# Weighing the values of two attention steps together in every second step

**Profiler page.** The page is one execution under the profiler, slowest core; times in us unless marked ns, Lnnn a source line. Parts: engine busy times, 40 slices in busy tenths (PEclk is TensorE's granted clock), DMA queues, the critical chain, the costliest instruction groups (busy, mean ns, idle before and its releaser), DMA issues.

```text
span 767.8 us, 13185 instructions
## 1 busy us (share of the span) xinstructions
PE 682.9 (89%) x4812; PEld 314.4 (41%) x4812; DVE 443.7 (58%) x1225; ACT 542.9 (71%) x660; POOL 273.4 (36%) x544
## 2 busy tenths in 40 slices
PE   0786878999889999999999999998999999999981
PEld 0333322232234554544555454454455545432221
DVE  5662441444246576776665758667675565714747
ACT  2366686989857776766776777685677778789970
POOL 1045367777201532723521163272451217240000
PEclk9889896999989999999999999999999999999995
DMA  3177101352721314242362242324336214116100
GB/s 123 39 218 288 56 0 56 107 167 67 228 91 44 135 49 141 80 160 89 123 204 64 79 135 84 106 80 160 112 111 211 80 48 137 39 60 243 56 1 27
DMA packets 34415, 82.48 MB, mean 107 GB/s; under 512 B 5900, under 2 KB 11155, under 8 KB 34352
## 3 DMA queue, kind: packets, MB, share of 16 engines
q1 hardware_dynamic: 29376, 72.94, 28.7%
q0 software_dynamic: 4544, 8.44, 3.3%
q10 hardware_dynamic: 432, 0.27, 0.2%
HBM read 49.16 MB, written 33.36 MB: 107 GB/s over the span
## 4 chain that ended last, share of the span: by engine, by line
PE 66%; DVE 15%; ACT 8%; DMA 4%; issue 3%; POOL 2%; SPq 2%; POOLq 0%; DVEq 0%
PE ps L1215 24%; PE ps L1204 13%; PE ps L1233 11%; PE ps L1177 8%; ACT ex L555 7%; PE ps L1116 5%; PE ps L1152 3%; PE ps L1190 1%; SPq L341 1%; DMA expert_in<-w_ex 1%; DMA expert_out<-ys_s,y_at 1%; DVE sq L869 1%; DVE qkT L679 1%; DMA xs_s<-expert_in 1%; DVE qkT L681 1%
## 5 line engine op out<-in xcount | busy, mean ns | idle before, releaser
L555 ACT ACTIVATE ex<-ps 128x1024 f32<-128x1024 f32 x512 | 494.1, 1022 | 181.8 <-PE ps L1204 177.4
L1215 PE MATMUL ps<-ex,vaug 128*9 128x512 f32 x2048 | 274.5, 609 | 5.1 <-DVE osb L948 4.5
L1204 PE MATMUL ps<-qst,kst 32*128 32x512 f32 x1024 | 170.1, 504 | 12.5 <-ACT ex L555 9.0
L1204 PEld LDWEIGHTS ps<-qst,kst 32*128 32x128 f32 x1024 | 68.6, 184 | 233.7 <-ACT ex L555 209.2
L477 POOL DMA_INDIRECT expert_out<-ys_s,y_at x78 | 79.0, 1012 | 201.0 <-DVE ys_s L694 183.6
L1233 PE MATMUL ps<-xs_hi,w_hi 128*128 128x256 f32 (+1 forms) x234 | 77.0, 329 | 0.0
L1177 PE MATMUL ps<-w_ex,hT 128*128 128x128 f32 (+1 forms) x468 | 62.6, 283 | 10.8 <-DVE attn L703 8.3
L963 DVE SCALAR_TENSOR_TENSOR ga<-th,ps 128x256 f32<-128x256 f32 (+1 forms) x117 | 48.5, 415 | 40.5 <-ACT th L565 40.0
L457 POOL DMA_INDIRECT expert_in<-xn_rows,slot x64 | 62.8, 982 | 22.8 <-issue 18.9
L1233 PE MATMUL ps<-xs_hi,w_lo 128*128 128x256 f32 (+1 forms) x234 | 65.7, 281 | 0.0
L1233 PE MATMUL ps<-xs_lo,w_hi 128*128 128x256 f32 (+1 forms) x234 | 65.6, 280 | 0.0
(11 more groups left out here) (208 smaller groups left out, 603.4 us busy)
## 6 DMA issues: line engine op xcount, KB each, us to landing
w_ex<-wpack SPq DMA_DIRECT2D x39, 544.0 KB, 3.7
parts<-qkT SPq DMA_DIRECT2D x64, 256.0 KB
kst<-parts SPq DMA_DIRECT2D x12, 512.0 KB, 4.6
qst<-parts SPq DMA_DIRECT2D x12, 512.0 KB, 6.1
xs_s<-expert_in SPq DMA_DIRECT2D x39, 129.0 KB, 3.8
expert_in<-w_ex SPq DMA_DIRECT2D x9, 512.0 KB, 7.5
x_all<-x SPq DMA_DIRECT2D x4, 512.0 KB, 3.4
xn_rows<-expert_out SPq DMA_DIRECT2D x4, 512.0 KB, 6.6
```

The source lines that it names most:

```text
L555: A(ex[:, st % 2, 2 * hp:2 * hp + 2, :], ps[:, 2 * hp:2 * hp + 2, :], ACT.Exp, scale=DH ** -0.5, bias=SHIFT).then_inc(s["exp_done"], 1)
L1204: last = M(ps[:, h, :], kst[n % 2][rows, kb * P:(kb + 1) * P], qst[n % 2][rows, qh * QH:(qh + 1) * QH], start=True, stop=True)
L1215: last = M(bank(O_BANK)[32 * h:32 * h + VA, :], vaug[:, n // GB % 2, kb, at:at + VA], ex[:, st % 2, h, :], start=(kb == 0), stop=(kb == JT ...
```

**Timings so far.**

- median of 3 runs: 767.08 us (766.42 to 770.77)
- profiled execution, its own time: 769.51 us
- profiled execution, span: 767.8 us
- TensorE busy, of the span: 682.9 us (89%)
- ScalarE busy, of the span: 542.9 us (71%)
- VectorE busy, of the span: 443.7 us (58%)
- granted TensorE clock, mean: 0.961 of full speed

**Reference program.**

```python
sc = (-jnp.einsum('bhqi,bhki->bhqk', q[..., :1], k[..., :1]) + jnp.einsum('bhqc,bhkc->bhqk', q[..., 1:], k[..., 1:])) / dh ** 0.5
at = jax.nn.softmax(sc, axis=-1)
out = jnp.einsum('bhqk,bhkc->bhqc', at, vv)
...
x = x + _L0_attn_ref(xn, Wq, Wk, Wv, Wo) + _L0_ffn_ref(xn, w_router, w_gate, w_up, w_down)
```

**Change tried.** Between step 68 (`PAIR0`) and step 222 (`PAIR1`) TensorE weighs nothing in odd steps, and in even steps it weighs the two steps before, one after the other. The exponentials rotate there over three buffers; the third lies in `xn_rows`, whose normalised rows have been scattered to the experts by then. ScalarE waits for that scatter once, at step 68. The load that later reuses `xn_rows` waits until the sums of the eight steps that hold step 222 are complete.

```diff
+PAIR0, PAIR1 = FFN0 + 2, 222
...
+        ex_third = xn_rows[:].rearrange("p t r -> p (t r)")[:, 2 * S:4 * S].rearrange("p (h q) -> p h q", h=HG)
+
+        def ex_of(st):
+
+            k = st % 3 if PAIR0 <= st < PAIR1 else st % 2
+            return ex_third if k == 2 else ex[:, k]
...
+            sp.wait_ge(s["pv_done"], PAIR1 // JT + 1)
...
             def exponents(st, hp):
+                if st == PAIR0:
+                    act.wait_ge(s["scattered"], 16 * TOP * NT)
                 act.wait_ge(s["scores_ready"], 2 * st + hp + 1)
-                A(ex[:, st % 2, 2 * hp:2 * hp + 2, :], ps[:, 2 * hp:2 * hp + 2, :], ACT.Exp,
+                A(ex_of(st)[:, 2 * hp:2 * hp + 2, :], ps[:, 2 * hp:2 * hp + 2, :], ACT.Exp,
...
                     last = M(bank(O_BANK)[32 * h:32 * h + VA, :], vaug[:, n // GB % 2, kb, at:at + VA],
-                             ex[:, st % 2, h, :], start=(kb == 0), stop=(kb == JT - 1))
+                             ex_of(st)[:, h, :], start=(kb == 0), stop=(kb == JT - 1))
...
-                if st:
+                if 0 < st <= PAIR0 or st > PAIR1:
+                    weigh(st - 1)
+                elif st and st % 2 == 0:
+                    weigh(st - 2)
                     weigh(st - 1)
```

**Outcome.** Change in run time: +4.4%.

The changed kernel takes 799.24 us (median of 4 runs, 797.84 to 804.08) against 766.75 us before (4 runs): a ratio of 1.0436, 95% interval 1.0404 to 1.0467, or 32.5 us more.

The account below looks back on a forecast made before the run. The prediction took TensorE, an in-order queue, to bound steps 68 to 221. A mean loss of 0.75 us per four-step cycle over 38.5 cycles gave 29 us, hence 796 us, range 776 to 814.

Parts of the forecast that it names:

- TensorE, an in-order queue, bounds the stretch: Steps 68 to 221: TensorE bounds the kernel at 2.94 us per step; the change removes no work, only moves weighings.
- An odd step can't end before its exponents: Odd steps: the next scores overwrite banks the exponents read, so 0.54, 1.94 and an estimated 0.15 us make 2.63 us.
- The odd step's other work is hidden under its exponents: Odd steps: TensorE's other work there fits within the 2.63 us from scores to next scores.
- The even step keeps its length: Even steps: old length, less 0.25 us for the first half of scores, plus 0.9 us for the second weighing; ScalarE idle.
- The sum: Cycle of four steps: 6.45 and 6.04 us, 12.49 against 11.50, so 0.99 us more; mean 0.75, 29 us over 38.5 cycles.
- the cut for lent work in odd steps: Extra transposes, about half of them in odd steps, are hidden there, so the mean loss per cycle was put at 0.75 us.
- The other side: Paired weighings take 1.5 rather than 1.87 us, lent work vanishes into odd steps: 0.35 us gained per cycle, 754 us; faster 0.09.
- The third buffer adds no work: Third exponentials buffer: no added work, and its wait is long fulfilled at step 68.

**Why the prediction held, and which of its sizes were off.**

The main cause: TensorE's work was spread over all steps, and the change took one of its parts, the weighing (multiplying a step's exponentials with the values), out of every odd step and put it into the even one. Without its weighing an odd step no longer covers its own exponents, and TensorE waits for them, because the next scores overwrite the banks that the exponents read; the weighing then stands in the even step, where ScalarE has nothing to do. The changed kernel took 799.24 us; with half of the odd steps' exponents left out it took 762.37 us, and with as many left out of the even steps 799.69 us. With the third buffer alone the kernel took 765.83 us, and with one weighing in every step, two steps late, and VectorE's copy of the sums moved to suit, 766.61 us, against 766.74 us for the kernel before, timed with them. So neither the buffer nor the lateness costs anything; the pairing does.

Point by point:

- *TensorE, an in-order queue, bounds the stretch, and the change only moves its work.* Held. Its 4812 matmuls are the same, the stretch of 144 steps is 30.15 us longer (423.13 to 453.28 us), and its waits for exponents between 200 and 660 us rose from 1.2 to 19.9 us.
- *An odd step can't end before its exponents: 0.54 us to their start, 1.94 us of them, an estimated 0.15 us to the next scores, 2.63 us in all.* The mechanism held and the estimate was too long: the second half of the next scores started 2.53 us after the odd step's scores, 0.05 us behind the end of the exponents.
- *The odd step's other work is hidden under its exponents.* Held. A cycle is two pairs of an odd and an even step. The long odd step, which holds an expert's last matmuls, fills 2.28 us on TensorE, the short one, without them, about 1.4 us; yet in both the second half of the next scores started 2.53 us after the odd step's scores, and so it did, to 0.1 us, in 68 of the 76 odd steps of the stretch. The long pair rose from 6.02 to 6.14 us and the short one from 6.19 to 6.96 us, so nearly the whole loss of this cycle, 0.77 of 0.89 us, is in the short pair; over 36 cycles it is 0.70 of 0.84 us.
- *The even step keeps its length, less 0.25 us for the first half of scores, plus 0.9 us for the second weighing.* The second weighing added 0.86 us. The 0.25 us for the first half of scores was mis-sized: when the exponents hold the halves apart, each takes 0.42 or 0.43 us, where the sum had left 0.18 us (0.43 less 0.25) for the second. So the wait costs more than its idle time shows: 19.9 us idle in 460 us are some 0.55 us a cycle, of 0.84 us lost. What hid this is that the old even step of the short pair had a wait of its own, 0.65 us from its scores to its gate and up matmuls (413.38 to 414.03 us) instead of 0.43. From the second half of scores on, the sum gave the short pair's even step 4.53 us (3.88 - 0.25 + 0.9, its old length 413.38 to 417.26 us); it took 4.43 us.
- *The sum: 0.99 us in the cycle at hand, 0.75 us in the mean, 29 us over 38.5 cycles, 796 us.* The same kind of cycle rose by 0.89 us (12.21 to 13.10), the mean of 36 cycles by 0.84 us, and 38.5 times that is 32 us; measured were 32.5 us. So the cut for lent work in odd steps (transposes and projections that only some steps hold), from 0.99 to 0.75 us, was too deep: between this cycle and the mean lie 0.05 us. The prediction took about half of the extra work to fall in odd steps; in the trace 16 odd steps of the stretch hold any and 48 even steps do. Where a short odd step held some (8 of 36 pairs) its pair rose by 0.32 to 0.36 us, elsewhere by 0.70 to 0.88 us: such work is hidden, but seldom stands there. In the cycle itself the short pair was put 0.20 us too long (7.16 us against 6.96) and the long pair 0.10 us too short (6.04 us against 6.14). These misses partly cancel: that the forecast came out only 3 us low is in part luck.
- *The other side: two weighings back to back take 1.5 us, and lent work vanishes into odd steps.* It fell: a pair takes 1.83 us against 1.94 us for two, 0.11 us gained per pair. What that is worth by itself no run shows; with half of the odd steps' exponents left out the 144 steps took 419.70 us, 3.4 us less than before the change, but that kernel also had less to wait for.
- *The third buffer adds no work.* Held: with the buffer alone the kernel took 765.83 us, a ratio of 1.0002 (0.9977 to 1.0028) to the kernel before.

**What to carry to other kernels.**

Where two engines hand a small set of buffers to and fro, keep each engine's work even from step to step: pooling TensorE's weighings into every second step made each engine wait for the other in turn, though TensorE's work stayed the same and it was the busier of the two. Before work is moved out of a step, ask what else in that step hides the partner's time, and what stands behind the moved work in the lists of the other engines: VectorE's copy, one step too early in its list, cost 51.6 us (818.18 against 766.61) where one weighing ran in every step, two steps late. And a wait that is filled with other work gives back only what that work doesn't cost by splitting a group that ran together: with the first weighing of the pair put between the two halves of the scores, TensorE's waits for exponents fell from 19.9 to 7.2 us, and the kernel still took 804.42 us.

**What the runs showed of the hardware.**

Four score matmuls, each on 32 partitions of its own, take 0.43 us to the next instruction when they stand together (408.31 to 408.74 us in the kernel before), and two of them take 0.42 or 0.43 us as well (424.96 to 425.38 us in the changed kernel; 418.32 to 418.75 us with the first weighing between the halves). The Trainium skill, "TensorE: Matmul & The Clock Gate", section "Why this matters for your kernels", says that matmuls with small K, placed at partitions 32 apart, run at the same time; these rows agree, 0.43 us for four as for two, and they show the other side of it: a group that is split in two costs its whole length twice.

In the run with one weighing per step, two steps late, and the copy in its old place, the holes of TensorE also cost clock. Its timeline round one of them:

```profile
567.99 0.72 PE L1216 MATMUL ps<-qst,kst 32*128 32x512 f32 x4
571.56 0.36 PE L1245 MATMUL ps<-xs_hi,w_hi 128*96 128x256 f32 x1 [2.85 <-DVE hT L978]
...
572.65 1.47 PE L1227 MATMUL ps<-xn_rows,vaug 128*9 128x512 f32 x8
```

and its stretches of 2 us (busy time and count of PE, PEld, DVE, ACT and POOL, then the granted clock, DMA share, GB/s):

```profile
569.00:571.00 2.00, 0.00 (x0) 0.00 (x0) 1.97 (x3) 1.47 (x2) 1.21 (x1) 1.00 0.00 0
571.00:573.00 2.00, 1.44 (x12) 1.04 (x16) 1.47 (x5) 0.38 (x1) 0.00 (x0) 1.00 0.00 0
573.00:575.00 2.00, 2.00 (x12) 0.72 (x4) 0.60 (x2) 0.00 (x0) 0.00 (x0) 0.53 0.03 8
575.00:577.00 2.00, 2.00 (x12) 1.46 (x12) 1.70 (x6) 1.07 (x2) 0.00 (x0) 0.61 0.00 0
577.00:579.00 2.00, 2.00 (x19) 0.89 (x18) 1.42 (x3) 0.87 (x1) 0.00 (x0) 1.00 0.00 0
```

After 2.85 us of idleness the granted clock fell to 0.53 and 0.61 of full speed, near the lower of its two levels (1.2 of 2.4 GHz), for some 4 us, and the weighing in that time took 1.47 us instead of 1.05 us. The clock fell only after TensorE was at work again. It also fell behind shorter holes, and not behind all of them: after 1.78 us of idleness that ended at 278.90 us it was 0.50 from 280 to 282 us, and after 1.71 us that ended at 412.99 us it stayed at 1.00 to 419 us. This was the profiled execution, 809.34 us at a mean granted clock of 0.952; the four others of this kernel took 818.08 to 821.28 us at 0.931 to 0.941, so part of its loss lies in the clock. The paired kernel's waits for exponents, most of them 0.2 to 0.4 us, cost none of it there: its granted clock was 1.00 in each 100 us from 300 to 700 us.
